# A last bank, an earlier first tile, and bias rows: five small edits to a four-layer image kernel on eight cores

### Which function is being tuned?

```
x: (8, 16, 16, 192)
# layer 0 and layer 3: attention in padded 14 x 14 windows, 12 heads of 16, then an MLP
y = ln(x); pad to 28 x 28; cut into 4 windows of 196 tokens
q, k, v = y @ qkv_w + qkv_b
attn = softmax(q*scale @ k.T + rel_h(q) + rel_w(q))
x = x + (attn @ v) @ proj_w + proj_b            # un-windowed, cropped
x = x + gelu(ln(x) @ mlp_w1 + b1) @ mlp_w2 + b2
# layer 1: x = x + swish(ln(x) @ W1 + b1) @ W2 + b2, 12 hidden channels
# layer 2: spectral mixing
xf = rfft2(x)                                    # 16 x 9 modes, real and imaginary
o1 = relu(complex_block_matmul(xf, w1) + b1)
o2 = softshrink(complex_block_matmul(o1, w2) + b2, 0.01)
x  = irfft2(o2) + x
```

### What does the change do?

Five edits. (1) The last unit's transposes go to PSUM bank 2 and no longer wait for a copy of an earlier unit. (2) The projection of tile 0 is finished before that of tile 1 is begun. (3) The biases of layer 2 become row 97 of its weights, against a row of the spectrum tiles that is 1 in the real half and 0 in the imaginary half; POOL sets these rows at the start of the program. ScalarE then applies the Relu in one pass for a channel group, and the second bias pass goes: VectorE thresholds straight from PSUM. The weights' load becomes two, and the biases leave the first block of constants. (4) The image products of layer 1 stand between the transposes of the two channel groups, in the place of three `keep_warm` matmuls; one `keep_warm` matmul stands ahead of the first. (5) In the first attention block the load of the Exp table stands behind the masking of the queries and no longer ahead of the copies of the queries.

```diff
-            PT = [ps[0:HALF, (4, 6)[u % 2], :] for u in range(UNITS)]
+            PT = [ps[0:HALF, (4, 6)[u % 2] if u < UNITS - 1 else 2, :] for u in range(UNITS)]
...
-                if u >= 2:
+                if 2 <= u < UNITS - 1:
                     pe.wait_ge(pt_saved[by_vector(u - 2)], saves(u - 2, by_vector(u - 2)))
...
                 projection(pe, 0, 0)
-                pe.wait_ge(corner_saved, 1)
-                projection(pe, 1, 0)
 
             def mlp_pe(pe):
                 pe.wait_ge(o_saved, OUTS)
                 projection(pe, 0, 1).then_inc(proj_done, 1)
+                pe.wait_ge(corner_saved, 1)
+                projection(pe, 1, 0)
                 pe.wait_ge(o_saved, OUTS + 1)
                 pe.wait_ge(corner_saved, 2)
                 projection(pe, 1, 1).then_inc(proj_done, 1)
...
                 if first:
                     N1.save_act(act, [1])
-                    load_table(ACT.Exp, 1)
...
                 for n in range(1, len(Q_ORDER) - 2):
                     masked_act(act, n)
+                if first:
+                    load_table(ACT.Exp, 1)
                 act.wait_ge(v_product, 1)
...
-            fw = sb("L2_weights", [CH, 2, 2, 3, CH])
-            fb = constants("L2_biases", CH).rearrange("p (n c t) -> p n c t", n=2, c=2)
-            spec, spec1, spec2, clip = [sb(n, [CH, 2, 2 * MODES]) for n in ("spectrum", "mixed_1", "mixed_2", "clipped")]
+            fw = sb("L2_weights", [CH + 1, 2, 2, 3, CH])
+            spec, spec1 = sb("spectrum", [CH + 1, 2, 2 * MODES]), sb("mixed_1", [CH + 1, 2, 2 * MODES])
+            spec2, clip = sb("mixed_2", [CH, 2, 2 * MODES]), sb("clipped", [CH, 2, 2 * MODES])
...
-                     (fw[:, :, :, 0:2, :].rearrange("p n c t o -> p (n c) (t o)"), a["L2_weights"])]
+                     (fw[0:CH, :, :, 0:2, :].rearrange("p n c t o -> p (n c) (t o)"), a["L2_weights"][0:CH]),
+                     (fw[CH:CH + 1, :, :, 0:2, :].rearrange("p n c t o -> p (n c) (t o)"), a["L2_weights"][CH:CH + 1])]
...
+            def bias_rows_pool(pool):
+
+                for n, tile in enumerate((spec, spec1)):
+                    for part in range(2):
+                        if n or part:
+                            pool.wait_ge(rows_set, 2 * n + part)
+                        nc.gpsimd.memset(tile[CH:CH + 1, :, part * MODES:(part + 1) * MODES], 1.0 - part
+                                         ).then_inc(rows_set, 1)
...
+                pe.wait_ge(rows_set, 4)
                 for c in range(2):
                     pe.wait_ge(f_ev, c + 1)
                     mix(ps[0:CH, M1_BANKS[c], 0:2 * MODES], 0, c, spec[:, c, :]).then_inc(m1, 1)
                 for c in range(2):
-                    pe.wait_ge(r1, 2 * c + 2)
+                    pe.wait_ge(r1, c + 1)
                     mix(ps[0:CH, M2_BANKS[c], 0:2 * MODES], 1, c, spec1[:, c, :]).then_inc(m2, 1)
+                keep_warm(1, IDLE_BANK)
                 for c in range(2):
-                    if c == 0:
-                        pe.wait_ge(f_ev, 2)
+                    if c == 1:
                         for t in range(TILES):
                             add_to_image(pe, t, ps[:, Y_BANKS[t], 0:C])
-                    else:
-                        keep_warm(3, IDLE_BANK)
                     pe.wait_ge(shr, c + 1)
...
                 for c in range(2):
                     act.wait_ge(m1, c + 1)
-                    for t in range(2):
-                        nc.scalar.activation(spec1[:, c, t * MODES:(t + 1) * MODES],
-                                             ps[0:CH, M1_BANKS[c], t * MODES:(t + 1) * MODES], ACT.Relu,
-                                             bias=fb[:, 0, c, t:t + 1]).then_inc(r1, 1)
-                for c in range(2):
-                    act.wait_ge(m2, c + 1)
-                    for t in range(2):
-                        nc.scalar.activation(spec2[:, c, t * MODES:(t + 1) * MODES],
-                                             ps[0:CH, M2_BANKS[c], t * MODES:(t + 1) * MODES], ACT.Identity,
-                                             bias=fb[:, 1, c, t:t + 1]).then_inc(r2, 1)
+                    nc.scalar.activation(spec1[0:CH, c, :], ps[0:CH, M1_BANKS[c], 0:2 * MODES], ACT.Relu).then_inc(r1, 1)
...
-                    dve.wait_ge(r2, 2 * c + 2)
-                    nc.vector.tensor_scalar(clip[:, c, :], spec2[:, c, :], -SHRINK, SHRINK, ALU.max, ALU.min
+                    dve.wait_ge(m2, c + 1)
+                    nc.vector.tensor_scalar(clip[:, c, :], ps[0:CH, M2_BANKS[c], 0:2 * MODES], -SHRINK, SHRINK, ALU.max, ALU.min
                                             ).then_inc(cl, 1)
                     dve.wait_ge(cl, c + 1)
-                    nc.vector.tensor_tensor(spec2[:, c, :], spec2[:, c, :], clip[:, c, :], ALU.subtract).then_inc(shr, 1)
+                    nc.vector.tensor_tensor(spec2[:, c, :], ps[0:CH, M2_BANKS[c], 0:2 * MODES], clip[:, c, :], ALU.subtract).then_inc(shr, 1)
...
                 pool.wait_ge(ones_by_pool_set, 2)
+                pool.wait_ge(rel_zeroed[0], 1)
+                pool.wait_ge(A0["rel_pos_zeroed"], 2)
+                F["bias_rows_pool"](pool)
+                pool.wait_ge(F["rows_set"], 4)
                 A0["N1"].wait_normalised(pool, TILES - 1)
                 A0["fill_keys_pool"](pool)
```

More of the change, by code:

```diff
@@ L71 @@
 for _name, _n in (("ident", 128), ("vectors", 2 * len(VECTORS)), ("q_masks", 4), ("rel_masks", 2), ("L0_k_b", 2), ("L3_k_b", 2), ("L0_b1", FT), ("L3_b1", FT),
-                  ("L2_biases", 8)):
+                  ):
     START[_name] = (sum(n for _, n in START.values()), _n)
@@ L1077, in fourier @@
             idft = sb("idft", [MH, 3, TOK])
-            fw = sb("L2_weights", [CH, 2, 2, 3, CH])
-            fb = constants("L2_biases", CH).rearrange("p (n c t) -> p n c t", n=2, c=2)
-            spec, spec1, spec2, clip = [sb(n, [CH, 2, 2 * MODES]) for n in ("spectrum", "mixed_1", "mixed_2", "clipped")]
+            fw = sb("L2_weights", [CH + 1, 2, 2, 3, CH])
+            spec, spec1 = sb("spectrum", [CH + 1, 2, 2 * MODES]), sb("mixed_1", [CH + 1, 2, 2 * MODES])
+            spec2, clip = sb("mixed_2", [CH, 2, 2 * MODES]), sb("clipped", [CH, 2, 2 * MODES])
             specT = sb("spectrum_T", [MH, 3, C])
-            loaded, negated = sem("L2_loaded"), sem("L2_negated")
+            loaded, negated, rows_set = sem("L2_loaded"), sem("L2_negated"), sem("L2_bias_rows_set")
             loads = [(dft[:, :, :], a["dft"].rearrange("(t p) m -> p t m", p=128)),
                      (idft[:, :, :], a["idft"].rearrange("(k p) t -> p k t", p=MH)),
-                     (fw[:, :, :, 0:2, :].rearrange("p n c t o -> p (n c) (t o)"), a["L2_weights"])]
+                     (fw[0:CH, :, :, 0:2, :].rearrange("p n c t o -> p (n c) (t o)"), a["L2_weights"][0:CH]),
+                     (fw[CH:CH + 1, :, :, 0:2, :].rearrange("p n c t o -> p (n c) (t o)"), a["L2_weights"][CH:CH + 1])]
             f_mm, f_ev = sem("L2_spectrum"), sem("L2_spectrum_saved")
             m1, r1 = sem("L2_layer1"), sem("L2_layer1_saved")
-            m2, r2 = sem("L2_layer2"), sem("L2_layer2_saved")
+            m2 = sem("L2_layer2")
             cl, shr = sem("L2_clipped"), sem("L2_shrunk")
@@ L1148, in act_part @@
                     act.wait_ge(f_mm, c + 1)
-                    nc.scalar.copy(spec[:, c, :], ps[0:CH, F_BANKS[c], 0:2 * MODES]).then_inc(f_ev, 1)
+                    nc.scalar.copy(spec[0:CH, c, :], ps[0:CH, F_BANKS[c], 0:2 * MODES]).then_inc(f_ev, 1)
                 for c in range(2):
                     act.wait_ge(m1, c + 1)
-                    for t in range(2):
-                        nc.scalar.activation(spec1[:, c, t * MODES:(t + 1) * MODES],
-                                             ps[0:CH, M1_BANKS[c], t * MODES:(t + 1) * MODES], ACT.Relu,
-                                             bias=fb[:, 0, c, t:t + 1]).then_inc(r1, 1)
-                for c in range(2):
-                    act.wait_ge(m2, c + 1)
-                    for t in range(2):
-                        nc.scalar.activation(spec2[:, c, t * MODES:(t + 1) * MODES],
-                                             ps[0:CH, M2_BANKS[c], t * MODES:(t + 1) * MODES], ACT.Identity,
-                                             bias=fb[:, 1, c, t:t + 1]).then_inc(r2, 1)
+                    nc.scalar.activation(spec1[0:CH, c, :], ps[0:CH, M1_BANKS[c], 0:2 * MODES], ACT.Relu).then_inc(r1, 1)
             def dve_part(dve, next_norm):
                 for c in range(2):
-                    dve.wait_ge(r2, 2 * c + 2)
-                    nc.vector.tensor_scalar(clip[:, c, :], spec2[:, c, :], -SHRINK, SHRINK, ALU.max, ALU.min
+                    dve.wait_ge(m2, c + 1)
+                    nc.vector.tensor_scalar(clip[:, c, :], ps[0:CH, M2_BANKS[c], 0:2 * MODES], -SHRINK, SHRINK, ALU.max, ALU.min
                                             ).then_inc(cl, 1)
                     dve.wait_ge(cl, c + 1)
```

(8 more changed lines are left out.)

### Where does the old version spend its time?

The page is one execution under the profiler, slowest core; times in us unless marked ns, Lnnn a source line. Parts: engine busy times, 40 slices in busy tenths (PEclk is TensorE's granted clock), DMA queues, the critical chain, the costliest instruction groups (busy, mean ns, idle before and its releaser), DMA issues.

```text
span 121.3 us, 3376 instructions; the slowest of 8 cores (120.3 to 121.3 us)
## 1 busy us (share of the span) xinstructions
PE 111.9 (92%) x1310; PEld 90.5 (75%) x1310; DVE 64.8 (53%) x181; ACT 74.8 (62%) x235; POOL 38.5 (32%) x103
## 2 busy tenths in 40 slices
PE   6988999689999989999899988999999999989991
PEld 6987987466677869985567978889666676868980
DVE  5843377768783760055303473437778976491011
ACT  4258386999895374362546027829999976547330
POOL 8599804107231079016700002570104351000000
DMA  4529349800059900229500000000000000000002
GB/s 100 114 38 178 90 80 216 190 6 0 5 92 247 198 30 24 39 33 280 151 0 0 5 0 0 0 0 5 3 0 5 0 5 0 8 0 0 0 0 65
DMA packets 6677, 6.70 MB, mean 55 GB/s; under 512 B 707, under 2 KB 5956, under 8 KB 6662
## 3 DMA queue, kind: packets, MB, share of 16 engines
q1 hardware_dynamic: 6470, 6.37, 24.0%
q10 hardware_dynamic: 192, 0.12, 0.4%
HBM read 6.29 MB, written 0.20 MB: 53 GB/s over the span
## 4 chain that ended last, share of the span: by engine, by line
PE 57%; ACT 12%; DVE 10%; DMA 7%; SPq 6%; issue 4%; POOL 1%; ACTq 0%; POOLq 0%
PE ps L710 9%; PE ps L578 7%; DMA vectors_along_channels<-in_along 7%; SPq L196 6%; PE ps L703 6%; ACT probs L952 5%; PE ps L541 5%; PE ps L604 4%; PE ps L512 3%; PE ps L558 2%; DVE L_ln_stats L222 2%; PE ps L642 2%; ACT xnT L265 2%; DVE x_n L248 2%; PE ps L1096 2%
## 5 line engine op out<-in xcount | busy, mean ns | idle before, releaser
L952 ACT ACTIVATE probs<-ps,neg_max 112x196 f32<-112x196 f32 (+1 forms) x64 | 26.6, 453 | 0.5 <-DVE neg_max L780 0.5
L780 DVE TENSOR_REDUCE neg_max<-ps 112x2 f32<-112x392 f32 (+1 forms) x32 | 16.7, 560 | 4.8 <-PE ps L541 3.3
L578 PE MATMUL ps<-constants_and_vectors,probs 112*98 112x112 f32 (+1 forms) x128 | 16.9, 268 | 1.2 <-ACT probsT L376 1.1
L578 PEld LDWEIGHTS ps<-constants_and_vectors,probs 112*98 112x98 f32 (+1 forms) x128 | 12.1, 127 | 5.8 <-issue 4.2
L952 ACT ACTIVATION_READ_ACCUMULATOR probs<-ps,neg_max 112x1 f32 (+1 forms) x64 | 15.1, 236 | 0.0
L191 PE MATMUL ps<-idle_operand 128*128 128x128 f32 x90 | 13.9, 304 | 1.0 <-DVE idle_operand L1301 1.0
L191 PEld LDWEIGHTS ps<-idle_operand 128*128 128x128 f32 x90 | 12.8, 217 | 1.0 <-DVE idle_operand L1301 1.0
L201 ACT ACT_TABLE_LOAD x9 | 11.5, 1283 | 1.3 <-PEq L1384 1.2
L710 PE MATMUL ps<-xnT,L_w 96*128 96x256 f32 x48 | 11.9, 383 | 0.2
L376 DVE COPY probsT<-ps 98x448 f32<-98x448 f32 (+1 forms) x16 | 10.0, 633 | 2.0 <-PE ps L578 2.0
L541 PE MATMUL ps<-k_pair,q_pair 64*112 64x196 f32 x96 | 10.5, 345 | 0.0
(11 more groups left out here) (121 smaller groups left out, 190.3 us busy)
## 6 DMA issues: line engine op xcount, KB each, us to landing
L_w<-in_L_conv_mlp_w SPq DMA_DIRECT2D x4, 576.0 KB, 8.0
k_pair<-in_key_onehot SPq DMA_DIRECT2D x6, 98.0 KB, 3.0
L_w_qkv<-in_L_qkv SPq DMA_DIRECT2D x2, 192.0 KB
L_w_proj<-in_L_proj SPq DMA_DIRECT2D x2, 192.0 KB, 5.7
L_rel_pos<-in_L_rel_pos SPq DMA_DIRECT2D x15, 24.5 KB, 2.1
L_w_qkv<-in_L_qkv SPq DMA_DIRECT2D x2, 144.0 KB, 3.4
vectors_along_channels<-in_along SPq DMA_DIRECT2D x1, 288.0 KB, 4.5
dft<-in_dft SPq DMA_DIRECT2D x1, 288.0 KB, 5.4
```

The lines of the kernel that those rows point to most:

```text
L578: mm = nc.tensor.transpose(PT[u][:, at:at + q], probs[0:q, u % RING, t, HALF * k:HALF * k + HALF], start[0:q, 0:q])
L780: nc.vector.tensor_reduce(neg_max[0:rows, u % RING, :], S[s_bank(u)][0:rows, :, :], AXX, ALU.max, negate=True).then_inc(max_done, 1)
L952: ex = nc.scalar.activation(probs[0:rows, u % RING, t, :], S[s_bank(u)][0:rows, t, :], ACT.Exp, bias=neg_max[0:rows, u % RING, t:t + 1], a ...
```

### What were the times without the change?

| | us |
|---|---|
| median of 3 runs | 122.88 (122.87 to 158.03) |
| the profiled execution | 123.14 |
| its span on the slowest core (core 2) | 121.3 |
| spans of the eight cores | 120.3 to 121.3 |
| PE busy (matmul) | 111.9 (92%) |
| ACT busy | 74.8 (62%) |
| DVE busy | 64.8 (53%) |
| POOL busy | 38.5 (32%) |
| chain of waits, by engine | PE 57%, ACT 12%, DVE 10%, DMA 7%, DMA issue on SP 6% |

### What was predicted before the run?

TensorE was taken to bound the kernel, busy for 92% of the span. Terms 0.5 + 0.8 + 0.6 + 0.1 gave 2.0 us at most; 1.9 was taken, for 121.0 us, 8 times in 10 between 120.2 and 121.8.

### What happened to the run time?

The edit saved 0.64% of the run time.

The changed kernel takes 122.70 us (median of 20 runs, 121.31 to 123.22), the kernel before 122.93 us beside it: a ratio of 0.9936, 95% interval 0.9914 to 0.9959, or 0.6% faster where 1.5% was forecast. The ratios in this document leave out slow executions, that is, those in which a whole die ran at a lower clock and those over 1.5% above the fastest of their kernel, among them 158.03 and 135.86 us of the kernel before, and 123.15, 123.17 and 123.22 us of the changed kernel. The medians of all 20 differ by 0.23 us, or 0.2% only. The profiled execution took 122.99 us, with a span of 121.2 us on its slowest core.

What follows compares the result with a forecast made beforehand.

Steps and rivals of the forecast that it cites:

- the freed bank: End of both attention blocks: last transposes no longer wait for ScalarE's copy; 0.24 us per block, 0.5 in both.
- the projections: Both attention blocks: tile 0 waits for two projections instead of three, so its normalisation starts 0.39 us earlier; 0.8 us in both.
- layer 2: Between mixing and second transposes: without ScalarE's bias passes, 0.70 us of idle matmuls shrink to one of about 0.12; 0.6 us saved.
- the table load: First attention block: the Exp table's 1.28 us go into idle ScalarE time, but another load holds the block later; 0.1 us.
- thinner idle matmuls and GpSimd's row settings: Strongest way to slower: row settings delay the key filling, thin idle matmuls lower TensorE's clock; time ends at 123.5 us.
- The rival of 119.7 us: Strongest way to more: if work before 20 us counts, the Exp table's 1.28 us come on top; near 119.7 us.

### Why was the prediction wrong?

The prediction said 121.0 us, by 0.5 us from the freed bank, 0.8 from the projections, 0.6 from layer 2 and 0.1 from the table load. The kernel takes 122.70 us and gains 0.6%. Of the 1.70 us between the two, 1.09 are a fall of TensorE's clock (122.70 us against 121.61 in the executions without one), and 0.61 lie in the terms of the sum and in the spread between the cores.

**The step that failed** is the clock in layer 2. The prediction counted 0.6 us of gain there, had TensorE mix without a break, and put the wait that the change adds ahead of the mixing at nothing.

**The main cause: TensorE's clock falls in layer 2 on some cores.** In 11 of 20 executions of the changed kernel one or two of the eight cores drop to the lower clock level, 1.2 GHz, for about 3.4 us in the middle of the mixing. Such a core ends near 121.1 us where the others end near 119.1, and the slowest core is the time: 122.88 us with a fallen core, 121.61 without. The drop costs 1.67 us in layer 2 itself (8.07 us from the first mixing matmul to the inverse transform, against 6.40 on a core beside it). The two fallen cores of the profile lose another 0.3 us at the scores of layer 3, but that is not the fall's: in a profiled execution of the same kernel in which no clock fell, six of the eight cores lose the same 0.3 us in that attention block (21.10 to 21.12 us where the others take 20.78 and 20.83). What causes it stays open.

**What brings the fall is one wait of the change, met long before.** The bias rows that GpSimd sets in the first microseconds are waited for between the last product into the spectrum and the first mixing matmul. That costs 0.09 us of TensorE's time (1.32 us from the start of the last products into the spectrum to that of the mixing, 1.23 before). Five measurements bear on it. With the wait moved ahead to where TensorE waits for VectorE anyway, the kernel took 121.25 us, a ratio of 0.9856 (0.9831 to 0.9881), and no core fell in layer 2. With a wait of this kind added to the kernel before and nothing else, 3 of 12 executions had a fallen core. With the attention's edits taken back and the wait kept, 5 of 12 executions had one, though layer 2 is not reached earlier there. With the attention's edits alone, and no wait added, no core of 32 fell. With the wait kept and one idle matmul in the gap, the time was 121.81 us and no core of 32 fell, which is too few to show that the idle matmul holds the clock. Of the kernels that ran beside each other on one chip, 9 of 192 core executions with the wait show a mean clock of 0.986, and of 256 without it (176 of the kernel before, 32 with the attention's edits alone, 48 with the wait moved) one, which fell near 11 us behind a wait for a transfer. Leaving that one out, at one common rate all nine would lie on the side of the wait about once in 2,300 times. Taken together, the counts are 27 of 440 core executions with the wait and without the idle matmul, and that 1 of 416 of the others (304 of the kernel before, 32 with the attention's edits alone, 32 with the idle matmul, 48 with the wait moved). The places are known only for profiled executions, three cores in all; for the others the mean clock alone stands.

How a wait of 0.09 us does it, and why on one core and not on the next, stays open. In the 3.40 us ahead of the fall on core 1 of the profiled execution TensorE was busy for 2.94 us, with two gaps, of 0.31 and 0.14 us; cores 3, 4 and 5 of the same execution were busy for the same 2.94 us there and kept their clock, and so did all eight cores of the profiled execution of the kernel before with the wait added (2.94 and 2.95 us). The Trainium skill, page "TensorE: Matmul & The Clock Gate", section "A second HAM failure mode: psum-queue depth-cycling", tells of a kernel whose TensorE idles briefly between groups of matmuls often enough that its clock swings between the two levels. The trace here agrees in part: core 1 shows a clock of 0.51 in layer 2 with no idle time over 0.31 us just ahead of it, but it falls once and does not swing.

**The prediction had the danger in the wrong place.** It named thinner idle matmuls and GpSimd's row settings as the way to lose, for a time of 123.5 us. The idle matmuls that go (three down to one) lie behind the stretch in which the clock fell, and the row settings cost 0.18 us, told with the table load below. It looked for the clock where matmuls were removed, and passed over a wait that was added where TensorE's work had gaps already. It also spoke of one kernel time, where the metric is the slowest of eight: a fall on 14 of 160 cores is enough to reach 11 of 20 executions.

**The terms of the sum, on cores whose clock holds** (core 7 before and after, 120.25 and 118.68 us; each number is a difference of starts on that core, the last one up to the core's end):

| stretch | before | after | gain | forecast |
|---|---|---|---|---|
| start to the first scores | 15.43 | 15.20 | 0.23 | 0.1 |
| attention 0, to the turning of the inverse behind the corner outputs (L594) | 21.19 | 20.79 | 0.40 | 0.24 |
| attention 0, from there to the first residual add | 2.67 | 2.48 | 0.19 | 0.39 |
| MLP and layer 1, to the first mixing matmul | 21.32 | 21.42 | -0.10 | 0 |
| layer 2, to the inverse transform | 6.86 | 6.40 | 0.46 | 0.6 |
| inverse transform to the scores of layer 3 | 13.12 | 13.12 | 0 | 0 |
| attention 3, to the first residual add | 23.86 | 23.47 | 0.39 | 0.63 |
| from there to the end | 15.80 | 15.80 | 0 | 0 |

They sum to 1.57 us, not 1.9. Without any fall the kernel's 121.61 us would have lain in the range of 120.2 to 121.8. The first row does not hold for all cores: the first scores start at 15.35 to 15.95 us before and at 15.05 to 15.84 after, in the mean 0.11 us earlier, which is what was forecast. In the rows from there to the residual add and in layer 2 the cores agree within 0.1 us, but for one core of each profile that loses about 1 us behind the first scores, and for the two that fall.

- Bank of the last unit, forecast 0.24 us from TensorE's idle time on the matmul row. It gave 0.40. The row's gap is counted from a modelled end of the matmul before; the weight loads of the same transposes had stood still for 0.44 us, and that came nearer.
- Projections, forecast 0.39 us, one projection's time. It gave 0.19, because the second half of tile 0 now waits 0.18 us for VectorE's scaled outputs, which the projection in between had covered. The two errors cancel in attention 0 (0.59 against 0.63) and were found only stretch by stretch.
- Attention 3 gave 0.39 us and not 0.59, since on core 7 the way from the border products to the last outputs (L619 to L604) took 0.50 us and not 0.31. The last stretch of the block goes one way or the other from core to core: it had its full gain (2.48 or 2.49 us) on six of eight cores in the profile of the kernel with the wait for the rows moved, and on four of eight with the attention's edits alone, and took 2.75 to 2.79 us on the others. What causes it stays open.
- Layer 2, forecast 0.6 us: the four pieces went from 2.18 to 1.75 us, 0.43 less. The idle matmul that stays takes 0.22 us, not 0.12: each of these matmuls is two instructions in the trace (0.70 us were six instructions, so three matmuls), and the prediction divided by six. The last transposes take 0.40 us of the chain where they took 0.26.
- Table load: the chain of the profiled core ran over the load of the vectors along channels, so 0.1 us was forecast. On core 7 before the change, the chain ran over the table load itself (1.28 us) and no such transfer, and the stretch behind it shortened by 0.41 us. The row settings took 0.18 of it back: GpSimd now works from 4.39 to 5.99 us, where it had been idle since 4.28, and VectorE's first normalisation beside it (from 4.67 us) takes 0.55 us and not 0.38. This differs from core to core. In five profiled executions of kernels with row settings the longer of the two normalisations takes 0.43 to 0.59 us on 32 of 40 cores, and 0.38 to 0.40 on the other eight; in three profiled kernels without them it takes 0.38 us on all 24. So the slower normalisation comes with the edits of layer 2; that GpSimd's work at its side is what slows it is argued, as no kernel was run with the row settings alone. The rival of 119.7 us had this right in kind, not in size: TensorE's products follow at once and bind.

### What carries over to other kernels?

A wait that is always met is not free on TensorE (0.09 us here): put it where the engine waits anyway, above all next to stretches in which TensorE has gaps already. When the metric is the slowest of many cores, ask of every edit what it may do on one core in sixteen, and look at the clock of all cores in all runs before a change is given up: here one moved line turned 0.6% into 1.4%. Before you call a rare fall gone, work out how many you should have seen: none of 32 cores says little where one in sixteen falls. Read a term of the sum on several cores, for the slowest core's chain may run over a transfer that the others never wait for.

### What did the runs show of the hardware?

- The granted clock went to 0.5 for about 3.4 us after a stretch in which TensorE was busy for 2.94 of 3.40 us, with gaps of 0.31 and 0.14 us. The same 2.94 us on three other cores of that execution were followed by no fall. With one met wait more ahead of the mixing, which costs 0.09 us, a core's mean clock was 0.986 in 27 of 440 core executions, and in none of the 304 of the kernel before whose clocks were kept.
- A second fall, on one core, came at 11 us behind 1.24 us in which TensorE waited for a transfer (kernel with the wait moved).
- Once the clock had fallen, TensorE was busy for all of the 3.5 us, and work continued at 0.48 us a product and not 0.24 until the clock was back at 1.00.
- VectorE's 96x288 threshold took 0.45 us read from PSUM, where it had taken 0.31 us read from the ScalarE copy; the subtraction took 0.45 us either way (core 7, before and after):

```profile
64.49 0.31 DVE L1167 TENSOR_SCALAR clipped<-mixed 96x288 f32<-96x288 f32 x1 [4.93 <-ACT mixed L1159]
```

```profile
63.07 0.45 DVE L1168 TENSOR_SCALAR clipped<-ps 96x288 f32<-96x288 f32 x1 [4.31 <-PE ps L1101]
```

- VectorE's first normalisation took 0.55 us on core 7 after the change, where GpSimd was setting the bias rows beside it, and 0.38 us before the change, where GpSimd was idle. The rows of core 7 after the change, GpSimd's four settings first:

```profile
4.39 0.72 POOL L1110 MEMSET spectrum<- 1x288 f32 x2
5.17 0.82 POOL L1110 MEMSET mixed<- 1x288 f32 x2
```

```profile
4.67 0.55 DVE L248 TENSOR_SCALAR x_n<-x_res,L_ln_moments,L_ln_rstd 128x192 f32<-128x192 f32 x1
...
5.33 0.38 DVE L248 TENSOR_SCALAR x_n<-x_res,L_ln_moments,L_ln_rstd 128x192 f32<-128x192 f32 x1
```

The second normalisation kept its 0.38 us though GpSimd was still at work, and on 8 of 40 cores neither was slower, so it is not every operation that is held.
